# An LSTM and a spiking layer, step by step: o through ScalarE before it is turned, f in two halves of 32 columns, the second layer one step later

**Trace summary.** The page is one execution under the profiler, slowest core; times in us unless marked ns, Lnnn a source line. Parts: engine busy times, 40 slices in busy tenths (PEclk is TensorE's granted clock), DMA queues, the critical chain, the costliest instruction groups (busy, mean ns, idle before and its releaser), DMA issues. The chain is left out here.

```text
span 2224.5 us, 218563 instructions
## 1 busy us (share of the span) xinstructions
PE 1513.8 (68%) x94208; PEld 1339.2 (60%) x94208; DVE 1712.0 (77%) x10524; ACT 602.5 (27%) x4097; POOL 547.5 (25%) x2576
## 2 busy tenths in 40 slices
PE   4667666766666676666666666666666666666665
PEld 4556666665666566666656666666666666666664
DVE  5677777777777777777777777777777777777775
ACT  1222222222222222222222222222222222222221
POOL 2222222222222222222222222222222222222222
PEclk9999999999999999999999999999999999999998
DMA  2000000000000000000000000000000000000000
GB/s 70 4 3 3 4 3 3 3 3 3 3 4 3 3 3 3 3 3 4 3 3 3 3 3 3 4 3 3 3 3 3 3 4 3 3 3 3 3 3 5
DMA packets 73115, 10.40 MB, mean 5 GB/s; under 512 B 72096, under 2 KB 72224, under 8 KB 72832
## 3 DMA queue, kind: packets, MB, share of 16 engines
q1 hardware_dynamic: 72256, 8.94, 2.6%
q10 hardware_dynamic: 832, 1.05, 0.1%
HBM read 7.87 MB, written 2.10 MB: 4 GB/s over the span
## 5 line engine op out<-in xcount | busy, mean ns | idle before, releaser
L151 PE MATMUL ig_ps<-wh_sb,h_pad 128*32 128x64 f32 x32768 | 673.8, 223 | 677.8 <-DVE h_pad L238 671.3
L151 PEld LDWEIGHTS ig_ps<-wh_sb,h_pad 128*32 128x32 f32 x32768 | 513.3, 110 | 846.6 <-DVE h_pad L238 838.9
L268 ACT ACTIVATE gates_ig<-unit_ps 128x8 f32<-128x8 f32 x1024 | 182.1, 178 | 1358.7 <-DVE unit_ps L220 1358.7
L282 POOL TENSOR_TENSOR decay<-u,a_unit 128x4 f32<-128x4 f32 x1024 | 204.6, 200 | 1292.6 <-DVE u L205 1292.6
L151 PE MATMUL rec_ps<-v_sb,spikes 128*2 128x64 f32 x16368 | 419.5, 220 | 7.3 <-DVE spikes L208 5.6
L151 PE MATMUL o_ps<-wh_sb,h_pad 128*16 128x64 f32 x16384 | 420.2, 220 | 0.8 <-issue 0.7
L151 PE MATMUL f_ps<-wh_sb,h_pad 128*16 128x64 f32 x16384 | 419.8, 220 | 0.6 <-issue 0.6
L220 DVE STREAM_TRANSPOSE unit_ps<-ig_ps 128x64 f32<-128x64 f32 x1024 | 271.5, 265 | 133.9 <-PE ig_ps L151 23.0
L238 DVE SCALAR_TENSOR_TENSOR h_pad<-gate_o,unit_ps 128x4 f32<-128x4 f32 x1024 | 162.9, 159 | 228.5 <-ACT unit_ps L278 228.4
L151 PEld LDWEIGHTS o_ps<-wh_sb,h_pad 128*16 128x16 f32 x16384 | 294.4, 98 | 1.2 <-issue 1.2
L151 PEld LDWEIGHTS f_ps<-wh_sb,h_pad 128*16 128x16 f32 x16384 | 294.1, 98 | 0.8 <-issue 0.8
(11 more groups left out here) (60 smaller groups left out, 1123.8 us busy)
## 6 DMA issues: line engine op xcount, KB each, us to landing
x_seed<-x SPq DMA_DIRECT2D x128, 16.0 KB, 2.1
x_res<-x SPq DMA_DIRECT2D x128, 16.0 KB, 1.7
out<-out_unit SPq DMA_DIRECT2D x128, 16.0 KB, 1.4
wx_sb<-wx SPq DMA_DIRECT2D x1, 1024.0 KB, 7.5
wh_sb<-wh SPq DMA_DIRECT2D x1, 1024.0 KB, 9.3
bias_sb<-bias ACTq DMA_DIRECT2D x1, 384.0 KB, 3.5
eye_sb<-eye ACTq DMA_DIRECT2D x1, 256.0 KB, 9.7
wt_sb<-wt SPq DMA_DIRECT2D x1, 256.0 KB, 10.2
```

The costliest lines, as they stand in the source:

```text
L151: last = nc.tensor.matmul(ps[C * j:C * j + rows, 0:hi - lo], left(k), w[:, k, j, lo:hi], start=start and k == 0, stop=k == HALVES - 1, ski ...
L268: nc.scalar.activation(gates_ig[:, :, :, :].rearrange("p k g b -> p (k g) b"), igt_ps.rearrange("p (m r) -> p m r", r=ROWS)[:, :, BATCH * ...
L282: nc.gpsimd.tensor_tensor(decay[:, :], u[:, :], a_unit[:, :], ALU.mult).then_inc(decay_ready, 1)
```

**Timings so far.**

| what | before |
|---|---|
| median of 3 runs | 2223.9 us (2222.36 to 2225.5) |
| the profiled execution | 2226.3 us, span 2224.5 us |
| PE (matmul) busy | 1513.8 us, 68%, 94,208 instructions |
| PEld (weight load) busy | 1339.2 us, 60% |
| DVE (VectorE) busy | 1712.0 us, 77%, 10,524 instructions |
| ACT (ScalarE) busy | 602.5 us, 27% |
| POOL (GpSimd) busy | 547.5 us, 25% |
| granted TensorE clock | 0.994 of full speed |

**Task.**

```python
def step(carry, xw_t):                       # layer 0, LSTM
    prev_h, prev_c = carry
    a = xw_t + prev_h @ Wh                   # xw = x @ Wx + b
    i = sigmoid(a[:, :H]); f = sigmoid(a[:, H:2*H]); o = sigmoid(a[:, 2*H:3*H]); g = tanh(a[:, 3*H:])
    next_c = f * prev_c + i * g
    next_h = o * tanh(next_c)
    return ((next_h, next_c), next_h)
x = x + hs
def step(carry, wx_t):                       # layer 1, spiking; wx = x @ W.T
    ut, st = carry
    ut = a * (ut - st) + (1.0 - a) * (wx_t + st @ Vz)
    st = (ut - 1.0 > 0)
    return ((ut, st), st)
x = x + spikes
```

**Modification.**

- o: ScalarE takes tanh of o's sums as they lie in rows (64 columns, PSUM to PSUM), and VectorE then turns the result into SBUF, behind the scan. Before, VectorE turned the sums ahead of the scan and ScalarE took tanh of 4 columns.
- f: its 64 columns for each group are two products of 32 columns; the second writes other rows of the same 32 columns. The turn of f reads 32 columns in place of 64, and TensorE has twice as many matmuls for f, each of half the columns, in the steps and in the seeding.
- The spiking layer follows nine steps behind in place of eight. At a chunk's first step the turn of wy comes behind h instead of ahead of it, and TensorE makes wy while the recurrent product of that step still belongs to the chunk before.
- GpSimd doubles x ahead of time, so that y (doubled) is one addition after h; the half goes into the weights of W and into the copy that is added to the spikes.
- The scan's multipliers and tanh of c move to the bank of f's turn.

```diff
-        ft_ps = ft_bank[:, 0:HB]
+        ft_ps, c_tanh = ft_bank[:, 0:C], ft_bank[:, 2 * HB:2 * HB + KB]
+        scan_mul = ft_bank[:, 3 * HB:3 * HB + 3 * KB].rearrange("p (m s) -> p m s", s=3)
...
-            for ps, gates, rows, turned in ((ig_ps, (I, G), TALL, igt_ready), (f_ps, (F,), ROWS, ft_ready),
-                                            (o_ps, (O,), ROWS, ot_ready)):
+            for ps, gates, rows, turned in ((ig_ps, (I, G), TALL, igt_ready), (f_ps, (F_LOW, F_HIGH), TALL, ft_ready),
+                                            (o_ps, (O,), ROWS, o_ready)):
...
-                        nc.tensor.matmul(ps[C * j:C * j + rows, 0:HB], ones_bf[:, lefts], bias_bf[:, j, lo:hi],
+                        nc.tensor.matmul(ps[C * j:C * j + rows, 0:hi - lo], ones_bf[:, lefts], bias_bf[:, j, lo:hi],
...
-                product(f_ps, ROWS, lambda k: h_left(s, k, ROWS, at), wh_sb, False, *F).then_inc(f_summed, 1)
+                product(f_ps, ROWS, lambda k: h_left(s, k, ROWS, at), wh_sb, False, *F_LOW)
+                product(f_ps, TALL, lambda k: h_left(s, k, TALL, ROWS + at), wh_sb, False,
+                        *F_HIGH).then_inc(f_summed, 1)
...
-            if spiking:
-                vv = t - STEPS
-                pe.wait_ge(s_ready, vv + 1)
...
+            if spiking and (s > 0 or ending):
+                pe_rec(pe, s, t - LAG)
...
-            dve.wait_ge(o_summed, t + 1)
-            nc.vector.transpose(ot_ps, o_ps[:, 0:HB]).then_inc(ot_ready, 1)
             dve.wait_ge(scan_ready, 3 * (t + 1))
             nc.vector.tensor_tensor_scan(ft_bank[:, HB:HB + 3 * KB],
-                                         scan_mul[:, :, :].rearrange("p m s -> p (m s)"),
+                                         ft_bank[:, 3 * HB:3 * HB + 3 * KB],
                                          scan_add[:, :, :].rearrange("p m s -> p (m s)"),
                                          0.0, ALU.mult, ALU.add).then_inc(c_ready, 1)
+            dve.wait_ge(o_ready, t + 1)
+            nc.vector.transpose(ot[:, :], o_rows).then_inc(h_parts, 1)
             if spiking and s == 0:
-                dve_wy(dve, t)
-                dve.wait_ge(h_halved, t)
-            dve.wait_ge(tanh_ready, t + 1)
+                dve.wait_ge(y_ready, t)
+            dve.wait_ge(h_parts, 2 * (t + 1))
...
-                act.wait_ge(ot_ready, t + 1)
-                nc.scalar.activation(by_half(gate_o[:, :]), batch_rows(ot_ps), ACT.Tanh)
+                act.wait_ge(o_summed, t + 1)
+                nc.scalar.activation(o_rows, o_ps[:, 0:HB], ACT.Tanh).then_inc(o_ready, 1)
...
-            nc.gpsimd.tensor_scalar(by_step(h_half[:, :, :]), h_chunk, 0.5, None,
-                                    ALU.mult).then_inc(h_halved, STEPS)
-            pool.wait_ge(h_halved, t0)
-            pool.wait_ge(xr_in, 2 * t0)
-            nc.gpsimd.tensor_tensor(y_new[:, :, :], h_half[:, :, :], x_res[:, :, :],
+            pool.wait_ge(x_doubled, t0)
+            nc.gpsimd.tensor_tensor(by_step(y_new[:, :, :]), h_chunk, by_step(x_twice[:, :, :]),
                                     ALU.add).then_inc(y_ready, STEPS)
```

More of the change, by code:

```diff
@@ L20 @@
 I, G, F, O = ((g * HB, (g + 1) * HB) for g in range(GATES))
+F_LOW, F_HIGH = (F[0], F[0] + C), (F[0] + C, F[1])
 STEPS = 8
@@ L24 @@
 LAST = TIME - STEPS
+LAG = STEPS + 1
 KB = HALVES * BATCH
@@ L72, in build @@
         x_res = sb("x_res", [128, HALVES, ROWS])
+        x_twice = sb("x_twice", [128, HALVES, ROWS])
         h_pad = sb("h_pad", [128, STEPS + 1, HALVES, WIDE])
-        h_half = sb("h_half", [128, HALVES, ROWS])
         gates_ig = sb("gates_ig", [128, HALVES, 2, BATCH])
-        gate_o = sb("gate_o", [128, KB])
-        scan_mul = sb("scan_mul", [128, KB, 3])
+        ot = sb("ot", [128, HB])
         scan_add = sb("scan_add", [128, KB, 3])
@@ L91, in build @@
         unit_ps, ft_bank = bank("unit_ps"), bank("ft_ps")
-        igt_ps, ot_ps, c_tanh = unit_ps[:, 0:HB], unit_ps[:, HB:2 * HB], unit_ps[:, 2 * HB:2 * HB + KB]
-        ft_ps = ft_bank[:, 0:HB]
+        igt_ps, o_rows = unit_ps[:, 0:HB], unit_ps[:, HB:2 * HB]
+        ft_ps, c_tanh = ft_bank[:, 0:C], ft_bank[:, 2 * HB:2 * HB + KB]
         scan = ft_bank[:, HB:HB + 3 * KB].rearrange("p (m s) -> p m s", s=3)
+        scan_mul = ft_bank[:, 3 * HB:3 * HB + 3 * KB].rearrange("p (m s) -> p m s", s=3)
         wy_ps, rec_ps = bank("wy_ps"), bank("rec_ps")
@@ L127, in build @@
         ft_ready = sem("ft_ready")
-        ot_ready = sem("ot_ready")
+        o_ready = sem("o_ready")
         ig_ready = sem("ig_ready")
@@ L131, in build @@
         c_ready = sem("c_ready")
-        tanh_ready = sem("tanh_ready")
+        h_parts = sem("h_parts")
         h_ready = sem("h_ready")
         h_kept = sem("h_kept")
-        h_halved = sem("h_halved")
+        x_doubled = sem("x_doubled")
         y_ready = sem("y_ready")
@@ L170, in pe_seed, with pe_rec, pe_step @@
             last.then_inc(seeded, STEPS)
-        def pe_step(pe, lstm, spiking, more, t0, s):
+        def pe_rec(pe, s, vv):
+            pe.wait_ge(s_ready, vv + 1)
+            if isinstance(vv, int) and vv == 0:
+                left = lambda k: cond_sb[:, BATCH * k:BATCH * (k + 1)]
+            else:
+                left = lambda k: spikes[:, k, (s - 2) % STEPS, :]
+            product(rec_ps, BATCH, left, v_sb, True).then_inc(rec_summed, 1)
+        def pe_step(pe, lstm, spiking, ending, more, t0, s):
             t = t0 + s
@@ L184, in pe_step, with pe_chunk, dve_wy, dve_spike @@
                 product(wy_ps, ROWS, lambda k: y_new[:, k, :], wt_sb, True).then_inc(wy_summed, STEPS)
-            if spiking:
-                vv = t - STEPS
-                pe.wait_ge(s_ready, vv + 1)
[L188 to L192, removed]
+            if spiking and (s > 0 or ending):
+                pe_rec(pe, s, t - LAG)
             if lstm and more and s == STEPS - 1:
                 pe_seed(pe, t0 + STEPS, t + 1)
-        def pe_chunk(pe, lstm, spiking, more, t0, steps):
+        def pe_chunk(pe, lstm, spiking, ending, more, t0, steps):
             for s in steps:
-                pe_step(pe, lstm, spiking, more, t0, s)
-        def dve_spike(dve, s, vv):
+                pe_step(pe, lstm, spiking, ending, more, t0, s)
+        def dve_wy(dve, t0):
+            dve.wait_ge(wy_summed, t0)
+            nc.vector.transpose(wy[:, :, :].rearrange("p k r -> p (k r)"),
+                                wy_ps[:, 0:HALVES * C]).then_inc(wy_ready, STEPS)
+        def dve_spike(dve, slot, vv, t0=None):
             dve.wait_ge(rec_summed, vv + 1)
@@ L204, in dve_spike @@
             dve.wait_ge(u_parts, 2 * (vv + 1))
+            if t0 is not None:
+                dve_wy(dve, t0)
             nc.vector.tensor_tensor(by_half(u[:, :]), rec[:, :, 0:BATCH], by_half(drive[:, :]),
@@ L207, in dve_spike @@
             dve.wait_ge(u_ready, vv + 2)
-            nc.vector.tensor_scalar(spikes[:, :, s, :], by_half(u[:, :]),
+            nc.vector.tensor_scalar(spikes[:, :, slot, :], by_half(u[:, :]),
                                     THRESHOLD, None, ALU.is_gt).then_inc(s_ready, 1)
-        def dve_wy(dve, t0):
-            dve.wait_ge(wy_summed, t0)
-            nc.vector.transpose(wy[:, :, :].rearrange("p k r -> p (k r)"),
-                                wy_ps[:, 0:HALVES * C]).then_inc(wy_ready, STEPS)
         def dve_lstm(dve, s, t, spiking):
-            for ps, unit, summed, ready in ((ig_ps, igt_ps, ig_summed, igt_ready),
-                                            (f_ps, ft_ps, f_summed, ft_ready)):
+            gate_o = ot[:, :].rearrange("p (k r) -> p k r", r=C)[:, :, BATCH * s:BATCH * (s + 1)]
+            for ps, unit, summed, ready in ((ig_ps[:, 0:HB], igt_ps, ig_summed, igt_ready),
+                                            (f_ps[:, 0:C], ft_ps, f_summed, ft_ready)):
                 dve.wait_ge(summed, t + 1)
-                nc.vector.transpose(unit, ps[:, 0:HB]).then_inc(ready, 1)
+                nc.vector.transpose(unit, ps).then_inc(ready, 1)
             dve.wait_ge(ig_ready, t + 1)
@@ L224, in dve_lstm @@
                                            op1=ALU.mult).then_inc(scan_ready, 1)
-            dve.wait_ge(o_summed, t + 1)
-            nc.vector.transpose(ot_ps, o_ps[:, 0:HB]).then_inc(ot_ready, 1)
             dve.wait_ge(scan_ready, 3 * (t + 1))
             nc.vector.tensor_tensor_scan(ft_bank[:, HB:HB + 3 * KB],
-                                         scan_mul[:, :, :].rearrange("p m s -> p (m s)"),
+                                         ft_bank[:, 3 * HB:3 * HB + 3 * KB],
                                          scan_add[:, :, :].rearrange("p m s -> p (m s)"),
                                          0.0, ALU.mult, ALU.add).then_inc(c_ready, 1)
+            dve.wait_ge(o_ready, t + 1)
+            nc.vector.transpose(ot[:, :], o_rows).then_inc(h_parts, 1)
             if spiking and s == 0:
-                dve_wy(dve, t)
-                dve.wait_ge(h_halved, t)
```

(79 more changed lines are left out.)

**Forecast.** The recurrence from h to h, 2.08 us over 1,024 steps, was taken to bound the kernel. Turn and product of f nearly cancel, o ties, and 0.1 to 0.15 us saved per chunk gives 2,208 us from 2,223.9; range 2,165 to 2,310.

**Effect.** The edit cost 1.1% of the run time.

| | median us | ratio to the kernel before (95% interval) |
|---|---|---|
| before | 2224.6 (2222.4 to 2225.5, 4 runs) | |
| changed | 2248.3 (2246.7 to 2251.1, 4 runs) | 1.0109 (1.0092 to 1.0127) |

The account below looks back on a forecast made before the run.

Parts of the forecast that it names:

- the pace of f's rounds: In f's split product: rounds follow each other after 0.03 us, eight take 0.24 us, 0.02 to 0.03 later than now.
- The shorter turn: VectorE's turn of f, with half the columns: estimated 0.03 us less, nearly cancelling the longer product.
- Little from the steps: Ordinary steps: f's turn and product nearly cancel and o ties, so little of the gain comes from them.
- o as a tie: o's turn, now behind the scan, ends about 0.03 us before h; counted as a tie with tanh of c.
- The chunk's edge: First step of each eight, 2.33 us: wy's 0.23 us turn moves behind h; 0.1 to 0.15 us kept per 16.93 us.
- The seeding: f's sums at a chunk's start: longer seeding with f split takes back some 0.03 us of the edge's gain.
- The collision that the prediction expected: On VectorE at a chunk's first step: part of wy's turn, moved behind h, collides with the next ig turn.
- A reading that was wrong: VectorE's second layer fits into the 0.76 us in which TensorE waits, so only the recurrence chain counts.
- The other side: Issue holds each f round at 0.055 us: f 0.43 us, steps 0.18 more, seedings 0.25 more, about 2,430 us; slower 0.38.

**Why the prediction was wrong.**

It said 2,208 us, 0.7% faster; measured were 2248.3 us, 1.1% slower. That is inside the range that it gave, but the other way than it held likeliest.

**The main cause.** The split of f into two products of 32 columns. With f put back whole and the rest of the change kept, the kernel took 2207.5 us; with the split alone on the kernel before, 2269.7 us. So the split costs 41 to 46 us, and the rest of the change saves 17. The two profiled spans, with f split and with f whole in the rest of the change, differ by 39 us: 26 lie between step 24 and step 1008 (36 ns in each ordinary step but the second of a chunk) and 11 in the first 24 steps.

**The step that failed: the pace of f's rounds.** The prediction took it that a round of f's matmuls over the four column groups follows the last after 0.03 us, from one round of the seeding, so that the doubled product would end 0.02 to 0.03 us later and the shorter turn would pay for it. In the changed kernel's trace the first five rounds do start 29 ns apart (56 ns before, over 64 columns). The matmuls behind them start 12 ns apart on the mean and at last 17 (7 at that pace). f's last matmul starts 967 ns after h, in place of 871 with f whole, and f's turn 1229 ns in place of 1158: 71 ns later, not 20 to 30. The one round that the pace was read from was of four bf16 matmuls for the bias, ahead of float32 rounds of 64 columns, and could not show what a row of short ones does. With the second half's weight loads at 16 columns in place of 32 (that kernel leaves out f's second half as such) the turn stayed at 1229 ns: it is the number of matmuls, not the width of their weights. Nor is it their short rows: o's product right behind, still 16 matmuls over 64 columns, now starts its matmuls 17 ns apart within a round in place of 7. What in TensorE sets the 17 ns was not tried by itself; that it is issue is argued from the count.

The Trainium skill, page "TensorEngine Tiling (Array Packing)", section "Instruction Overhead", states that each matmul has about 60 cycles of overhead and that a free dimension of 1 takes as long as one of 60. That would make the short rounds nearly as long as the old ones from the first. The trace does not agree: the first five rounds took half the time of the old ones, and only the later ones fell behind.

**The shorter turn was right.** It was put at 0.03 us less; it took 231 ns in place of 265. 71 less 34 is the 37 ns by which f's tanh, the scan, c's tanh and h all come later than with f whole (2.100 against 2.063 us).

**"Little from the steps" hid a gain and a loss.** Without the split an ordinary step is 24 ns shorter than before (2.063 us in place of 2.087). 17 to 18 ns of it come from a move that the prediction did not count: the scan's multipliers lie in PSUM, and ScalarE writes f's tanh there in 158 ns in place of 176. With the multipliers back in SBUF the step was 17 ns longer and the kernel 13.8 us slower. Some 6 ns more are c's tanh, 158 ns in place of 164 since it moved to the other bank; that is read from the traces and was not run alone.

**o as a tie was right.** Its turn ends 16 ns ahead of c's tanh. The new place of o seems to have bought nothing by itself, since in an ordinary step the scan ends 223 to 224 ns after f's tanh before and after; o's route was not run alone.

**The chunk's edge gave nothing.** The prediction kept 0.1 to 0.15 us of each chunk, from the turn of wy (the spiking layer's input product, 0.23 us) leaving the path of h. The first step took 2.322 us before and 2.323 after. By moving the second layer's work behind h, the change also put VectorE's jump back to the head of its loop between that work and the first turn of i and g, where it stood ahead of the turn of the spiking product. With f whole, i and g were turned 1.20 us after h in place of 1.10, though its product was only 0.03 us later (its last matmul started 733 ns after h in place of 706). With two chunks in each pass of VectorE's loop the first step fell from 2.33 to 2.145 us wherever the jump was gone, and the kernel from 2207.5 to 2195.0 us. A chunk without the jump and with f whole took 16.63 us in place of 16.93 before; less the 24 ns of each of its eight steps, the edge then gave 0.11 us, the size that the prediction had kept. The seeding was mis-sized as well: the first product of a chunk starts 447 ns after h in place of 318 with f whole, 0.13 us and not 0.03. That alone would hold the first step at 2.30 us, as the same loop with f split showed. The collision that the prediction expected, of wy's turn with the next turn of i and g, did not come: that turn starts 936 ns after h in the second step as in the others. With f whole the second step is still 33 ns longer (2.096 us against 2.063), because VectorE's instruction for the scan's addend, i times g, takes 202 ns in place of 166 there, while GpSimd adds the spikes to the output; why it does was not tried.

**A reading that was wrong.** The prediction put VectorE's work for the second layer into the 0.76 us in which TensorE waits for h. In the trace before it lies behind h, from 0.15 to 0.79 us after it, while TensorE computes the sums of i and g. In an ordinary step that changes nothing, since i and g are turned at 0.935 us; in a chunk's first step, where the jump stood ahead of that work, it held that turn until 1.10 us.

**The start was left out.** Twice the matmuls for f are more code for TensorE, and its first passes waited 12.1 us on issue in place of 5.0 (6.7 with f whole and the rest kept); step 24 came 8.7 us later. That the waits are the fetching of code is argued from where they stand, and was not tried by itself. The granted clock of TensorE averaged 0.89 of its upper level (2.4 GHz) between 24 and 86 us, against 0.94 before and 1.00 with f whole, where step 24 was reached at 86.4 us; so a part of the 8.7 us may be the clock's. The clock is not needed for it, though: with the split alone on the kernel before it was 0.94, as before, and step 24 came 8.5 us later, with 12.5 us of such waits.

**The other side** was named with the mechanism that the runs bear out, rounds held by the number of their matmuls in place of their columns, but priced at 0.055 us for every round and so at 2,430 us. The truth lay between: a lead of five quick rounds, then the slower pace.

**What to carry to other kernels.**

Before a matmul is cut into more and shorter ones, read the pace from a row of short ones as long as the one that is planned: one short round among long ones shows the columns' pace, not that of the instructions. A tile that is turned faster pays only as far as its sums are not later; here 34 ns bought cost 71. And when work changes its place in a loop, look at where the loop's jump back comes to stand on each engine: the gain at the chunk's edge was lost to a jump that moved onto the path.

**What the runs showed of the hardware.**

- A row of matmul pairs (weight load and matmul, float32, over four column groups) kept 7 ns from start to start for the first 20 of 32 pairs, and then fell to 12 to 17 ns. In the kernel before, with 64 columns for each and 14 ns on the mean (56 ns a round), no step shows the slower pace; in the changed kernel o's 16 matmuls over 64 columns, right behind f's, show it too (17 ns within a round in place of 7).
- ScalarE's tanh of 4 columns took 158 ns into PSUM and 176 into SBUF, from PSUM in both cases.
- With f whole and the jump back of VectorE's loop ahead of a chunk's first turn of i and g, VectorE was idle there for 0.34 to 0.35 us. The wait is put down to the product of i and g, but without the jump it is 0.19 us in the same step, and the turn comes 0.15 us sooner. The Trainium skill, page "Advanced Engine Details and Errata", section "Control Flow Timing", gives about 51 ns for a jump and about 108 ns for one with a compare; the kernel before, where the jump stands ahead of the turn of the spiking layer's recurrent product and that turn waits for nothing else, shows 26.3 us of idle time there in all, 0.21 us for each of some 125 passes, about a third more than the two together.
